# Three moves in the opening of a conditioned feed-forward kernel: mean's matmul, the signs of pair 1, and the issue of the first quarter of x

**Profile.** One profiled execution on the slowest core, in us unless ns is written; L12 is line 12 of the kernel. 1 busy time (PEld: TensorE's weight loads), 2 busy tenths in 40 slices (PEclk: granted clock), 3 DMA queues, 4 the chain that ended last, 5 costly groups with the idle time before them and its releaser, 6 DMA issues.

```text
span 239.8 us, 2901 instructions
## 1 busy us (share of the span) xinstructions
PE 234.1 (98%) x1076; PEld 195.2 (81%) x1076; DVE 176.8 (74%) x213; ACT 135.5 (57%) x189; POOL 1.2 (0%) x5
## 2 busy tenths in 40 slices
PE   7799999999999999999999999999999999999995
PEld 7798878888887888888888888888888888888884
DVE  4988989996989679799999994887863452523054
ACT  5499888797999789985475541631513131322000
POOL 1000000000000000000000000000000000000000
PEclk9999999999999999999999999999999999999999
DMA  5999901586288946635612202110330660000045
GB/s 185 405 413 404 379 13 35 173 295 200 87 297 277 374 165 203 222 96 209 206 72 77 89 9 79 21 69 0 87 90 0 198 240 0 3 0 0 0 162 188
DMA packets 12509, 36.09 MB, mean 151 GB/s; under 512 B 1360, under 2 KB 2384, under 8 KB 12496
## 3 DMA queue, kind: packets, MB, share of 16 engines
q1 hardware_dynamic: 12352, 35.92, 42.6%
q10 hardware_dynamic: 144, 0.00, 0.0%
HBM read 33.82 MB, written 2.10 MB: 150 GB/s over the span
## 4 chain that ended last, share of the span: by engine, by line
PE 86%; DVE 5%; DMA 3%; ACT 3%; SPq 1%; issue 1%; DVEq 0%
PE psum L473 15%; PE psum L477 15%; PE psum L475 15%; PE psum L570 10%; PE psum L569 10%; PE psum L568 10%; DMA ring<-in_m 3%; DVE hidden L918 2%; PE psum L395 2%; PE psum L394 2%; PE psum L454 2%; PE psum L453 2%; PE psum L396 2%; PE psum L455 2%; DVE y_low L902 1%
## 5 line engine op out<-in xcount | busy, mean ns | idle before, releaser
L569 PE MATMUL psum<-w_low,y_high 128*128 128x512 f32 (+1 forms) x114 | 43.9, 385 | 0.0
L570 PE MATMUL psum<-w_high,y_low 128*128 128x512 f32 (+1 forms) x114 | 43.9, 385 | 0.0
L568 PE MATMUL psum<-w_high,y_high 128*128 128x512 f32 (+1 forms) x114 | 43.9, 385 | 0.0
L1065 DVE TENSOR_TENSOR y_low<-hidden,y_high 128x1024 fp32r<-128x1024 f32 x14 | 17.0, 1223 | 25.5 <-ACT y_high L771 25.3
L771 ACT CAST y_high<-hidden 128x1024 fp32r<-128x1024 f32 x14 | 14.7, 1054 | 35.0 <-PE psum L570 35.0
L473 PE MATMUL psum<-y_high,w_high 128*128 128x512 f32 x88 | 34.4, 391 | 0.0
L475 PE MATMUL psum<-y_low,w_high 128*128 128x512 f32 x88 | 34.3, 390 | 0.0
L477 PE MATMUL psum<-y_high,w_low 128*128 128x512 f32 x88 | 34.2, 389 | 0.0
L473 PE MATMUL psum<-y_high,plain_w_high 128*128 128x512 f32 x66 | 25.8, 391 | 0.0
L477 PE MATMUL psum<-y_high,plain_w_low 128*128 128x512 f32 x66 | 25.7, 389 | 0.0
L475 PE MATMUL psum<-y_low,plain_w_high 128*128 128x512 f32 x66 | 25.7, 389 | 0.0
(11 more groups left out here) (108 smaller groups left out, 402.2 us busy)
## 6 DMA issues: line engine op xcount, KB each, us to landing
ring<-in_m SPq DMA_DIRECT2D x34, 512.0 KB, 4.6
ring<-in_w SPq DMA_DIRECT2D x9, 512.0 KB, 3.8
hidden<-in_w SPq DMA_DIRECT2D x6, 512.0 KB, 12.8
scratch<-in_w SPq DMA_DIRECT2D x5, 512.0 KB, 4.1
hidden<-in_x SPq DMA_DIRECT2D x4, 512.0 KB, 6.0
scratch<-in_x SPq DMA_DIRECT2D x1, 2048.0 KB, 10.0
out<-scratch SPq DMA_DIRECT2D x7, 256.0 KB, 2.0
hidden<-in_cond_w SPq DMA_DIRECT2D x2, 128.0 KB, 2.2
```

Of the source, the lines that this page charges most:

```text
L568: nc.tensor.matmul(dst, h_high, w_high[:, w_set, m], start=start, stop=False, skip_group_check=part)
L569: nc.tensor.matmul(dst, h_high, w_low[:, w_set, m], start=False, stop=False, skip_group_check=part)
L570: return nc.tensor.matmul(dst, h_low, w_high[:, w_set, m], start=False, stop=stop, skip_group_check=part)
L1065: nc.vector.tensor_tensor(h_part(y_low, u), hidden_of(u).rearrange("p (h t) -> p h t", h=2), h_part(y_high, u).bitcast(F32), ALU.subtract)\
```

**Starting point.**

| | before |
|---|---|
| median of the timed runs | 241.37 us |
| span of the profiled execution | 239.8 us |
| TensorE busy | 234.1 us, 98% |
| VectorE busy | 176.8 us, 74% |
| ScalarE busy | 135.5 us, 57% |
| TensorE waits over 0.1 us, span start to 80 us | 1.1 for `mean_of`, 1.7 for the mixes, 0.2 at mean's matmul |
| last low part of pair 1 on VectorE | starts 34.70, takes 0.68 |
| first matmul of `first_pair` | 33.49 |
| first matmul of its second tile | 36.22 |

**Reference program.**

```python
y = einsum('bct,bcd->bdt', x, weights[itok])        # a 32x32 mix per batch, chosen from 16
def binary(w, base):                                # for w1, w3, w2 (1792 x 512)
    d = w - base
    return base + mean(abs(d)) * sign(d)
h = silu(y @ binary(w1, m1).T) * (y @ binary(w3, m3).T)
out = x + h @ binary(w2, m2).T                      # x: 32 x 32 x 512, float32
```

**Modification.** Mean's matmul stands in front of the last k of the first half of the second sign tile instead of in front of the third of four. On ScalarE the signs of pair 1 come before its sixth absolute sum (c = 5) instead of after its seventh. The transfer of the first quarter of x is issued by ScalarE, after that of the index, and no longer by SyncE.

```diff
--- before.py
+++ after.py
@@ -275,6 +275,8 @@
 
         HIGH, LOW = (w_high, plain_w_high), (w_low, plain_w_low)
 
+        x_dram = x.rearrange("(g b) c t -> (b c) g t", g=GROUPS)
+
         block = ctx.enter_context(nc.Block())
 
         @block.sync
@@ -282,8 +284,7 @@
             n = CANDIDATES // 2
             sp.dma_start(choices[:, 0:n, :], cond_w[:, 0:n, :]).then_inc(choices_in[0], 16)
             sp.dma_start(choices[:, n:2 * n, :], cond_w[:, n:2 * n, :]).then_inc(choices_in[1], 16)
-            x_dram = x.rearrange("(g b) c t -> (b c) g t", g=GROUPS)
-            for i in range(4):
+            for i in range(1, 4):
                 g = slice(2 * i, 2 * i + 2)
                 sp.dma_start(x_in[:, g, :], x_dram[:, g, :]).then_inc(x_loaded[i], 16)
             w1_flat = w1.rearrange("p u n -> p (u n)")
@@ -426,7 +427,7 @@
                         pe.wait_ge(early_base_read, half + 1)
                     dst = psum[:, SIGN_BANKS[u] + half, :]
                     for k in range(KT):
-                        if u == 1 and half == 0 and k == KT // 2:
+                        if u == 1 and half == 0 and k == KT - 1:
                             mean(gate, CHUNKS)
                         n = slice(k * P, (k + 1) * P)
                         b = half * KT + k
@@ -779,6 +780,7 @@
                     nc.scalar.copy(mix_diag[s, groups, s], left[half][s, 0, :, :]).then_inc(odd_placed, 1)
 
             nc.scalar.dma_start(itok[:], cond).then_inc(itok_in, 16)
+            nc.scalar.dma_start(x_in[:, 0:2, :], x_dram[:, 0:2, :]).then_inc(x_loaded[0], 16)
             act.wait_ge(const_ready, 1)
             nc.scalar.activation(warm[:], mean_of[:, 0:1], ACT.Silu)
 
@@ -811,8 +813,9 @@
             y_copy(6)
             early_read(0)
             for c in range(2, ACT_SUMS):
+                if c == ACT_SUMS - 2:
+                    w1_signs(1)
                 w1_abs(c)
-            w1_signs(1)
             early_read(1)
```

**Estimate beforehand.** TensorE, busy 98% of the span, was taken as the bound, so only its first matmul on x and its wait for the mean mattered: 241.37 - 0.3 + 0.12 gave about 241.2 us, range 240.8 to 241.6.

**After the run.** The edit cost 0.52% of the run time.

The changed kernel took 242.20 us in the median of 22 executions (241.83 to 245.56), beside 241.36 us before (241.14 to 241.78). The ratio is 1.0052, with a 95% interval of 1.0036 to 1.0068: slower, by 1.2 us in the mean of those that the ratio counts and 0.84 us in the median. The times of the changed kernel fall in groups. In 14 executions the mean granted clock of TensorE is 0.999 or 1.00 of full speed and the median time 242.08 us; in 7 it is 0.992 or 0.993 and the mean time 243.74 us; one, at 0.986, took 245.56 us and is left out of the ratio. None of these 22 executions of the kernel before looks like the second group; of 46 more that ran beside the experiments one does (243.94 us, clock 0.992).

A forecast was written before the change was run, and what follows sets the result against it.

The forecast's parts named there:

- The first matmul comes about 0.12 us later: At the start, ScalarE's second issue pushes its table load; idle time absorbs most, leaving plus 0.12 us at the first matmul.
- its one way to a slower kernel: At the start, x delays the candidates' second half beyond its spare half microsecond; matmuls slip about 0.7, 241.9 us; chance 0.07.
- A stop of about 0.3 us goes at mean's matmul: On TensorE, placing mean's matmul two matmuls, 0.45 us, later passes the last absolute sum waited for: minus 0.3 us.
- The signs of pair 1 fit into ScalarE's idle time, and its last sum stays in time: On ScalarE, 1.04 us of signs enter 0.60 us idle; last sum about 0.45 later, near 30.4, before mean at 30.55.
- SyncE's stream of w1 runs nearly 0.5 ahead, which helps VectorE's sums: On SyncE's queue, w1 goes nearly 0.5 us earlier, helping VectorE's sums but no matmul, as TensorE never waits for it.

**Why the prediction was wrong.**

The prediction was 241.2 us, no change: placing mean's matmul two matmuls later was to remove a stop of 0.3 us, and issuing the first quarter of x from ScalarE was to add 0.12 us at the start. The kernel became slower, 242.20 against 241.36 us, ratio 1.0052 (1.0036 to 1.0068), and lies outside the range of 240.8 to 241.6.

**Main cause.** Issuing the first quarter of x from ScalarE at 1.17 us puts it beside SyncE's issue, at 1.18, of the second half of the candidate weights, which the choosing of the mixes needs. That half landed at 4.62 us instead of 3.33, VectorE's first predicated copy, which chooses between the two halves, moved from 3.67 to 4.82, and TensorE's first matmul on x from 7.42 to 8.55. With only this issue put back on SyncE the kernel took 241.10 us, against 241.46 for the kernel before beside it; with only this issue moved, and mean's matmul and the signs at their old places, it took 241.91, with the first matmul on x at 8.03. The move costs twice: about 0.7 us by the late start (median 242.08 in the executions with a full clock, against 241.36), and another 1.6 us in the third of the executions whose mean clock was 0.992 or 0.993 of full speed. In the mean of the 21 executions that the ratio counts that is 0.7 + 1.63 x 7/21, or 1.2 us.

**"The first matmul comes about 0.12 us later."** This is the step that failed: it measured 1.13 us. It followed ScalarE alone, and there it held: the extra issue pushes the table load by 0.49 us and the first copy by only 0.09. But the choosing has a second input, the second half of the candidates. The prediction gave this second half 0.5 us to spare; it had 0.14 us (landed at 3.33, with VectorE busy until 3.53 and starting at 3.67), and it came 1.29 us later. With the issue of x written behind the table load, so that it went out at 1.24 but the table load was back at 1.18, the choosing still started at 4.23; with the issue held until 2.88 it started at 3.57 without a wait. So it is the meeting of the transfers and not ScalarE's work. The prediction named this case as its one way to a slower kernel, with a slip of 0.7 us, 241.9 us and a chance of 0.07. The mechanism in that sentence is the one that came, but the slip was 1.13 us and the clock was not in it, and the rows that the prediction used don't show how much time that half had to spare.

What in the path of the transfers is shared isn't settled. The data rate is not, at first: from 2.8 to 3.2 us the DMA engines were busy for 0.11 while 71 packets of the candidates were outstanding. Issued together, the transfers interleave. Issued at 2.88, x sent its first packet at 6.75, when 551 of the 768 packets of x that SyncE had issued earlier had started, and from there to 9.12 both queues started about as many, 206 and 217. So it is neither strict order of issue nor an equal share from the start. The Trainium skill, "DMA: Bandwidth & Descriptors", section "Issuing engines are not separate DMA queues", says that transfers from different issuing engines run on the same 16 DMA engines and interleave, and that issuing from several saves only the time of issue. The trace agrees on the interleaving, with packets of both queues between 2.92 and 4.15 us; the time of issue saved, 0.5 us on SyncE, was not all that changed here, as the first matmul came 1.13 us later.

**"A stop of about 0.3 us goes at mean's matmul."** Right in mechanism, and sized a little low: from the matmul in front of mean's to the one behind it were 0.79 us before and 0.37 in the changed kernel, 0.42 less. With the two moves around mean but the issue of x left on SyncE TensorE's first matmul on x was at 7.37, it had no wait for the mean, and the span was 0.5 shorter; the timed runs give 0.36 us (241.10 against 241.46, ratio 0.9979, 0.9958 to 0.9999). How much of that is the new place is open: in that profile the last sum ended at 30.11, against 30.35 before, so that in its old place, at 30.05, mean would hardly have waited either. And the gain doesn't add to the rest. The stop exists only because TensorE is ahead of the last absolute sum, and a start that is 1.13 us late removes it by itself: with x alone moved and mean in its old place the wait was gone too. The late start was in this way paid in part by the wait (1.13 - 0.42, about 0.7), and the move of mean was worth nothing beside it.

**"The signs of pair 1 fit into ScalarE's idle time, and its last sum stays in time."** Right: the sixth sum started 0.34 us later (28.16 to 28.50), the last ended at 30.26 in place of 29.93, and nothing waited for it.

**"SyncE's stream of w1 runs nearly 0.5 ahead, which helps VectorE's sums."** The issue does: the first chunk of m1 was issued at 3.15 instead of 3.65 us, and it landed at 11.0 instead of 11.7. But it also landed at 11.0 with the issue of x back on SyncE, so that isn't the move's doing, and VectorE's last absolute sum came no sooner (29.99, and 29.93 before).

**The clock was not in the sum.** The warm-up matmuls at the head of TensorE's program end at 5.63 us, and the later x comes, the longer TensorE idles: 1.75 us before, 2.91 in the profile of the changed kernel. That too short a bridge to x lowers the clock is shown by the kernel before with 9 instead of 13 warm-up matmuls: 2.69 us idle, then a granted clock of 0.61 and 0.53 from 7 to 11 us, and the matmuls on x took 9.01 us instead of 7.38, 1.63 more. That this is what did it in the changed kernel is shown by 20 warm-up matmuls there: all 12 executions at a clock of 1.00 and none above 242.77 us, where 8 of 22 had been lower. The size fits as well, 1.63 us against the distance of the two groups, 242.1 and 243.7. Open is what picks the executions. The profiled one of the changed kernel idled for 2.91 us and kept its clock, so the length of the stretch alone doesn't decide. No profile caught the changed kernel in an execution with a lower clock, and two of six with 9 warm-up matmuls, at 243.82 and 244.05 us with a clock of 1.00 on record, aren't explained. The levels fit what the Trainium skill, "TensorE: Matmul & The Clock Gate", section "Part 1: The HAM clock gate (the "warmup" mystery)", says of two states, 1.2 and 2.4 GHz: from 8 to 10 us the clock is 0.50, the lower one, and the 0.61 and 0.53 are stretches with some of the full one in them.

**What to carry to other kernels.**

When a transfer moves to another engine's queue, ask which transfer it will now leave beside, who needs that one first, and how long that one had to spare, read from its landing and not from its packets or its issue. Here half a microsecond of issue saved on one queue cost 1.1 us at the first matmul. A wait that an engine has only because it runs ahead closes by itself when the engine starts late, so gains before and after it don't add: reckon each change on the timeline that the others leave. And where warm-up matmuls bridge the time to the first real work, ask after each delay of that work whether they still reach it, and read the spread of the times, with the clock of each execution, beside the median: here 20 of them instead of 13 ended the slower group without lowering the median.

**What the runs showed of the hardware that was not expected.**

- A transfer of 512 KB issued by ScalarE at 2.88 us, behind three of the same size issued by SyncE, sent its first packet at 6.75, 3.9 us later; the same transfer issued at 1.17 sent its first at 2.92.
- ScalarE's queue issued a transfer at 1.24 us that stood in the program behind a table load (1.18 to 2.46) and an activation: here the issue did not wait for the engine's work.
- The delay of the candidates scatters where x is issued at 1.17 to 1.24 us: in one profile of each of four kernels the choosing started at 4.23, 4.29, 4.50 and 4.82 us. Whether that is the kernel or the execution isn't shown.
- The clock does not rise at the same moment in every execution: the same 13 warm-up matmuls took from 4.58 to 5.92 us in six profiles.
- With 2.91 us of idle time before x and 13 warm-up matmuls the clock held in one profile; with 2.69 us and 9 it fell in another. Over all executions it was lower in 8 of 22 of the changed kernel and in one of 68 of the kernel before.
